# Third sum of a graph network: five instead of four of eight gather classes taken beside the relation table

**Trace summary.** The page is one execution under the profiler, slowest core; times in us unless marked ns, Lnnn a source line. Parts: engine busy times, 40 slices in busy tenths (PEclk is TensorE's granted clock), DMA queues, the critical chain, the costliest instruction groups (busy, mean ns, idle before and its releaser), DMA issues. The chain is left out here.

```text
span 1965.4 us, 26876 instructions
## 1 busy us (share of the span) xinstructions
PE 1471.1 (75%) x7210; PEld 1225.1 (62%) x7211; DVE 860.1 (44%) x2563; ACT 345.6 (18%) x784; POOL 896.2 (46%) x932
## 2 busy tenths in 40 slices
PE   0577767767765998699999888378787697099993
PEld 0566656666651887678877676256665586078883
DVE  6533333333345688853222222356555775322112
ACT  0000000000003321232222121000000575022120
POOL 2777777777753000000366777677776000501110
PEclk9988888888887999899999999699999798589997
DMA  5343334333320000045798999588875000121104
GB/s 165 105 117 116 116 116 127 116 106 105 106 77 21 23 0 0 5 156 213 257 376 315 384 363 367 194 261 255 275 213 177 22 1 1 66 85 34 43 21 141
DMA packets 151783, 277.19 MB, mean 141 GB/s; under 512 B 24763, under 2 KB 82972, under 8 KB 151511
## 3 DMA queue, kind: packets, MB, share of 16 engines
q0 software_dynamic: 42864, 116.52, 19.7%
q1 hardware_dynamic: 59052, 83.19, 12.2%
q10 hardware_dynamic: 49722, 75.98, 10.7%
HBM read 166.32 MB, written 109.28 MB: 140 GB/s over the span
## 5 line engine op out<-in xcount | busy, mean ns | idle before, releaser
L518 POOL DMA_INDIRECT hT<-xn_d,idx_slot x416 | 404.0, 971 | 160.5 <-issue 122.8
L634 PE MATMUL bank<-sum_onehot,hT 128*128 128x128 f32 x1664 | 267.0, 327 | 163.1 <-DMA hT<-xn_d,idx_slot 133.4
L1303 POOL DMA_INDIRECT p_early_rows<-rel_d,srcrel_i x208 | 199.8, 961 | 413.3 <-ACTq L1362 336.8
L634 PEld LDWEIGHTS bank<-sum_onehot,hT 128*128 128x128 f32 x1664 | 246.0, 234 | 206.9 <-issue 97.2
L794 PE MATMUL bank<-hT,sum_onehot 128*128 128x256 f32 x832 | 208.1, 407 | 84.8 <-DMA hT<-rel_d,srcrel_i 49.9
L794 PEld LDWEIGHTS bank<-hT,sum_onehot 128*128 128x128 f32 x832 | 163.6, 202 | 129.4 <-DMA hT<-rel_d,srcrel_i 61.9
L731 POOL DMA_INDIRECT hT<-rel_d,srcrel_i x208 | 204.5, 983 | 73.2 <-issue 58.8
L244 PE MATMUL bank<-p_w_h,xTh 128*128 128x512 f32 x500 | 203.1, 406 | 29.9 <-DVE hT L1441 18.1
L1441 DVE COPY hT<-bank 128x512 f32<-128x512 f32 x125 | 86.4, 691 | 264.5 <-DMA rel_d<-hT 169.2
L245 PE MATMUL bank<-p_w_l,xTh 128*128 128x512 f32 x500 | 199.0, 398 | 0.0
L246 PE MATMUL bank<-p_w_h,xTl 128*128 128x512 f32 x500 | 198.8, 398 | 0.0
(11 more groups left out here) (328 smaller groups left out, 2148.8 us busy)
## 6 DMA issues: line engine op xcount, KB each, us to landing
rel_d<-hT ACTq DMA_DIRECT2D x240, 256.0 KB, 5.0
early_d<-p_early_rows SPq DMA_DIRECT2D x52, 512.0 KB, 6.1
hT<-early_d SPq DMA_DIRECT2D x52, 512.0 KB, 4.2
wd_s<-in_L_ffn_Wd SPq DMA_DIRECT2D x8, 1024.0 KB, 8.0
hT<-xn_d,idx_slot POOLq DMA_INDIRECT x416, 2.8
p_w_raw<-in_L_gnn_weight ACTq DMA_DIRECT2D x20, 256.0 KB, 4.0
sorted_d<-zeros SPq DMA_DIRECT2D x8, 514.0 KB, 3.7
se_rows<-sorted_d SPq DMA_DIRECT2D x8, 514.0 KB, 3.8
```

The costliest lines, as they stand in the source:

```text
L518: nc.gpsimd.indirect_dma_start(out=ring[:, s % RING, j, :], out_offset=None, in_=xn_d, in_offset=bass.IndirectOffsetOnAxis(ap=idx_slot[:, ...
L634: last = nc.tensor.matmul(sumT(b)[:, k, :], ring[:, s % RING, j, k * P:(k + 1) * P], onehot[:, slot, j, :], start=(j == 0), stop=(j == CH ...
L1303: nc.gpsimd.indirect_dma_start(out=rows[:, i, n, :].bitcast(I32), out_offset=None, in_=rel_rows, in_offset=bass.IndirectOffsetOnAxis(ap=sr ...
```

**Starting point.**

| what | value |
|---|---|
| median of three runs | 1964.99 us |
| the profiled execution, its own time | 1967.11 us |
| its span | 1965.4 us |
| TensorE matmul busy (L794, the third sum) | 208.1 us, 832 instructions |
| GpSimd busy | 896.2 us of the span (46%) |
| gathers beside the table (L1303) | 208, busy 199.8 us |
| gathers in the third sum (L731) | 208, busy 204.5 us |
| stores of early rows, 512 KB each | 52, median 6.1 us to landing |
| loads of early rows, 512 KB each | 52, median 4.2 us to landing |

**Computes.**

```python
def _L1_gnn_ref(h, weight, norm, edge_src, edge_dst, rel_type):
    h_all = jnp.einsum('ni,rio->nro', h, weight)
    msg = h_all[edge_src, rel_type] * norm
    agg = jax.ops.segment_sum(msg, edge_dst, num_segments=h.shape[0])
    return jax.nn.relu(agg)
...
    x = x + _L0_gnn_ref(_layernorm(x, axis=-1), src, dst, L0_gnn_weight, L0_gnn_bias)
    x = x + _L0_ffn_ref(_layernorm(x, axis=-1)[None], ...)[0]
    x = x + _L1_gnn_ref(_layernorm(x, axis=-1), L1_gnn_weight, edge_weight1, src, dst, edge_type_20)
    x = x + _L1_ffn_ref(_layernorm(x, axis=-1)[None], ...)[0]
```

**Modification.**

`EARLY` goes from 4 to 5: 5 x 52 gathers run beside the table and 3 x 52 in the sum. The loads of early rows grow from 512 to 640 KB a block, and `early_d` has 65 batches instead of 52. The two rings of the sum get different widths. The highest relation of each batch is found in two PSUM banks instead of one, since five classes of 104 columns do not fit in 512.

```diff
-CLASSES, EARLY = 8, 4
+CLASSES, EARLY = 8, 5
...
         EARLY_SLOTS, LATE_SLOTS = 2, 3
-        rows = shared.rearrange("p (s j d) -> p s j d", j=EARLY, d=D)
-        early_ring, late_ring = rows[:, 0:EARLY_SLOTS], rows[:, EARLY_SLOTS:EARLY_SLOTS + LATE_SLOTS]
-        assert LATE == EARLY
+        split = EARLY_SLOTS * EARLY * D
+        early_ring = shared[:, 0:split].rearrange("p (s j d) -> p s j d", j=EARLY, d=D)
+        late_ring = shared[:, split:split + LATE_SLOTS * LATE * D].rearrange("p (s j d) -> p s j d", j=LATE, d=D)
...
                     for k in range(EARLY):
-                        last = nc.tensor.matmul(bank[2][0:1, k * NG:(k + 1) * NG], need[:, k:k + 1],
+                        last = nc.tensor.matmul(bank[2 + k // CH][0:1, k % CH * NG:(k % CH + 1) * NG], need[:, k:k + 1],
                                                 ident[0:NG, 0:NG], start=True, stop=True)
...
-                by_key(nc.vector.tensor_reduce(highest_row[:, :], bank[2][0:1, 0:EARLY * NG]
-                                               .rearrange("a (b n) -> a b n", n=2 * BATCH), AX.X, ALU.max))
+                for k in range(0, EARLY, CH):
+                    part = min(EARLY - k, CH)
+                    by_key(nc.vector.tensor_reduce(highest_row[:, k * NB:(k + part) * NB], bank[2 + k // CH][0:1, 0:part * NG]
+                                                   .rearrange("a (b n) -> a b n", n=2 * BATCH), AX.X, ALU.max))
```

**Forecast.** The prediction took GpSimd's queue of gathers to bound the kernel in table and sum, with the early-row load taking over in the sum after the change: 1965 + 65 - 39 = 1991 us, predicted as 1990 us, range 1974 to 2003 us.

**Effect.** The edit cost 3.2% of the run time.

The changed kernel takes 2027.14 us, the median of four runs (2024.93 to 2035.35), against 1964.91 us for the kernel before in the same job. The ratio is 1.0325, 95% interval 1.0293 to 1.0358: 62 us slower. The forecast was slower, 1990 us, range 1974 to 2003 us.

What follows compares the result with a forecast made beforehand.

Steps and rivals of the forecast that it cites:

- the cost in the table stage: Table stage: 52 moved gathers queue behind the last ones, 63 us plus 1 or 2 us for stores, ending about 65 us later.
- The pace of 1.22 us: Table and sum: GpSimd starts 41 gathers in 50 us, one each 1.22 us.
- the cause in the sum: Sum: the two-slot load of early rows takes over as the limit, above GpSimd's 3.7 and TensorE's 3.8 us a block.
- the 4.35 forecast: Sum: a slot's cycle of load and product, (4.9 + 3.8) / 2, gives 4.35 us a block.
- the size of the gain in the sum, 39 us: Sum: the stage falls from 268 us to 52 x 4.4 = 229 us, a gain of 39 us.
- 4.5 us forecast: Sum, while expert weights load: landings lengthen, so a block takes 4.5 us.
- a DMA share of 0.93: Sum, while expert weights load: shorter blocks push the DMA share from 0.82 to 0.93 and lengthen the landings.
- the start of the sum: Sum: all 52 blocks counted at 4.4 us, 229 us, against the stage's 268 us, with no separate term for its start.
- The forecast of 229 us: Sum: length of the stage in the changed kernel, 52 x 4.4 us.

**Why the forecast had the direction but missed the size.**

**The main cause.** Moving 52 gathers (one class of eight) from the sum to the side of the relation table made the kernel 62 us slower, because GpSimd issues gathers one at a time, one each 1.25 us, in both places, and beside the table it was already the last to finish: its last gather started at 1236.1 us, ScalarE's last store of the table at 1229.0. The 52 gathers ran after the table, with TensorE busy 0.46 us in 50, and the sum's first matmul moved from 1250.1 to 1312.5 us. With those gathers and their 13 stores left out of the changed kernel, it took 1969.16 us instead of 2027.14. The sum gave nothing back: 269.7 us from first to last matmul, against 268.1. It was held by the load of early rows (the rows gathered beside the table, which the sum reads back from DRAM block by block); that load has two slots and is issued only when a block is done. With a third slot the sum took 216.0 us and the kernel 1970.11 us.

**Right: the cost in the table stage.** I had taken 52 x 1.22 us and 1 or 2 us for the stores, 65 us in all, on the path; the last gather starts 65.9 us later and the sum's first matmul 62.4 us. The pace of 1.22 us was read from a count of 41 gathers in 50 us, which includes those cut by the window's edges. They start 1.25 us apart, so 52 of them take 65 us without any store. The stretch from the last gather to the first matmul became shorter, 10.5 us after 14.0, which I had not forecast.

**Right: the cause in the sum.** I had expected that GpSimd's pace there (3.7 us a block) and TensorE's (3.8 us) would not be reached and that the two-slot load would take over, at (landing + product) / 2. Where no expert weights pass, the landing was estimated at 4.9 us and is 4.8, the product is 3.69 us, and the block takes 4.47 us against the 4.35 forecast. That two slots bind only now was shown too: a third slot in the kernel before changed nothing (1963.98 against 1963.69 us).

**Wrong: the size of the gain in the sum, 39 us, of which nothing came.** The failing term is the block while expert weights (eight transfers of 1 MB for a later stage, one behind every fourth early load) pass: 4.5 us forecast, 5.48 us measured, over 32 blocks 1.0 x 32 = 31 us. I had reckoned with a DMA share of 0.93 instead of 0.82 and landings a little longer. The share stayed at 0.83, as the blocks did not get shorter. Instead each of the transfers goes out on the same queue some 4 us ahead of an early load and is still under way, and that load lands in 8.3 us (median of eight) and not 4.8. With two slots, only one product of 3.7 us lies between issue and need. So TensorE stands still for 3.5 to 4.8 us at seven of the eight, and after five of them the matmuls run at a granted clock of 0.50 for a while: 8.6 to 9.8 us for two blocks that take 7.14 us after the other two. With the weights issued after the last early load, the blocks took 4.44 us from the start, the sum 237.8 us, and the kernel 2001.75 us. Of the 33.3 us that these 32 blocks saved, 23.4 are waits for early rows (46.4 to 23.0 us) and 10.0 are matmul time (128.8 to 118.8 us, at a mean granted clock of 0.91 and 0.99). With the weights on ScalarE's queue the kernel took 2011.34 us, so sharing the queue is a part of the delay and the rest comes with the transfer on either queue. The Trainium skill, page "DMA: Bandwidth & Descriptors", section "Queues, rings and completion order", says that each DMA engine takes turns between the queues it has work for; the landing of 7.5 us on a separate queue, shorter than 8.3 and longer than 4.8, agrees with it. The Trainium skill, page "TensorE: Matmul & The Clock Gate", section "What's actually happening", gives 1.2 GHz as the clock of an array that has been idle; the 0.50 after standstills of 4.35 and 4.81 us agrees.

**Wrong, smaller: the start of the sum.** I multiplied all 52 blocks by 4.4 us and set that against a measured stage that holds its own start. The first block's result came 10.6 us after the first matmul (1312.5 to 1323.1 us), so 6 us were missing. The forecast of 229 us, 6 us of start and 31 us behind the weights make 266 us; the measured stage is 269.7.

**Why these transfers looked harmless in the profile before.** There, too, a load behind a weight transfer landed in 6.5 us (median of eight) instead of about 4.1. But GpSimd's four gathers needed 5.0 us a block, and the delay hid behind them: from block 1 to 51 the mean is 5.03 us, 5.12 with weights and 4.85 without. The median landing of all loads, 4.2 us, did not show it, and I took that median for the shorter blocks.

**What stays open.** With the third slot the kernel is still slower than before, by 0.35% (interval 0.23 to 0.47%), since 62 us in the table stand against some 54 in the sum. No run shows why the stretch between the last gather and the sum got 3.5 us shorter, nor why the changed kernel takes 441.9 us from the sum's last matmul to its end, against 447.2 before. What keeps the landing at 7.5 us when the weights pass on another queue is not shown by a run either.

**What to carry to other kernels.**

Moving work between two stages that the same engine's queue bounds is no gain in itself: look at which engine finishes the receiving stage last, because only work that still ends before the stage does is free. In the stage that is relieved, work out the next limit from the slowest landing of its buffers and not from the median: where a load is issued only when its slot's block is done, slots x block time must cover one product plus the landing behind the largest transfer. A ring that is deep enough at one pace (two slots at 5 us a block) is too shallow at the next, and one more slot, in a buffer idle in that stage, made this stage 54 us shorter. Where a transfer is moved out of a stage, look at what its issue holds up: while SyncE issued the moved weights, VectorE stood idle for 11.9 us before its first step of the next stage, instead of 0.3.

**What the runs showed of the hardware that was not expected.**

- The pace of GpSimd's gathers does not depend on the load of the DMA engines: 37.8 us busy in 50 at a DMA share of 1.00 beside the table and at 0.75 alone, one start each 1.25 us.
- A 640 KB load issued some 4 us behind a 1 MB transfer landed in 8.3 us on the same queue and in 7.5 us with that transfer on another engine's queue (medians of eight); with no such transfer in the stage all loads landed in 4.8 us (median), at most 6.3.
- Two standstills of TensorE of 4.35 and 4.81 us within a dense stage were followed by a granted clock of 0.50 over a 4 us window, one of 3.52 us was not. So a late buffer can cost its wait and then up to 2.5 us more for a block (6.2 instead of 3.7 us).
- When SyncE issued the eight 1 MB transfers one behind the other, the eight issues took 20.1 us; among the early loads of the changed kernel each took 0.52 us. So a run of large transfers can hold the issuing engine, and with it the end of a stage.
